# Window attention on one core: score matmuls in two halves, one value matmul for two windows, VectorE's query and key product ahead of the minima, earlier token split

## What was changed

- The values' product takes 128 rows (two windows of 64 keys) in one matmul, over a copy of the transposed probabilities that has zeros off the two windows' blocks: 16 matmuls in the program for 32. Its output shares a bank with the values alone; the transposes get a bank of their own, and wait no longer for the copy of the mixed values.
- That copy of the transposed probabilities is made by two engines, 64 partitions each: ScalarE where it was, VectorE behind the minima.
- The scores of a step come in two halves: windows 0 and 1 first, then transposes and sums of squares, then windows 2 and 3.
- VectorE's product with the norms stands ahead of the two minima.
- Token split: ScalarE's part first in its step, GpSimd's ahead of the normalisation.

```diff
+        probs_t = sb("s2_probs_t", [P, 2, NT, HPG, 2, WIN])
...
# gpsimd step
+                if p == XS_STEP and s < NSEQ - 1:
+                    tokens_rest(s + 1)
                 if live(s, p, LAG_SCORE, first):
                     normalise(0)
                     normalise(1)
-                if p == XS_STEP and s < NSEQ - 1:
-                    tokens_rest(s + 1)
...
# scalar step
-                    nc.scalar.activation(probs_t[:, :, :, :, :].rearrange("p e t h q -> p (e t h q)"), tr_bank, ACT.Copy)\
-                      .then_inc(S["pt_done"], 1)
+                    nc.scalar.activation(probs_t[0:KEYS, :, :, :, 0, :].rearrange("p e t h q -> p (e t h) q"),
+                                         tr_bank[0:KEYS, :].rearrange("p (n q) -> p n q", q=WIN), ACT.Copy)\
+                      .then_inc(S["pt_first"], 1)
...
+                if p == XS_STEP and s < NSEQ - 1:
+                    tokens_high(s + 1)
                 if ln and p == LN_STEP + 2:
                     inverse_std(f)
...
-                if p == XS_STEP and s < NSEQ - 1:
-                    tokens_high(s + 1)
...
# vector step
-                if score:
-                    least(0)
-                    least(1)
                 if norm:
                     m = n - LAG_NORM
                     dve.wait_ge(S["inv_done"], m + 1)
                     dve.wait_ge(S["add_done"], 2 * m + 2)
...
                     write_qk(p).then_inc(S["norm_done"], 1)
+                if score:
+                    least(0)
+                    least(1)
+                if live(s, p, LAG_VALUE, first):
+                    m = n - LAG_VALUE
+                    if not (first and p == LAG_VALUE):
+                        dve.wait_ge(S["pv_done"], m)
+                    dve.wait_ge(S["tr_done"], m + 1)
+                    nc.vector.tensor_copy(probs_t[KEYS:P, :, :, :, 1, :].rearrange("p e t h q -> p (e t h) q"),
+                                          tr_bank[KEYS:P, :].rearrange("p (n q) -> p n q", q=WIN))\
+                      .then_inc(S["pt_second"], 1)
...
# tensor step
+                    scores(range(0, NT))
                 if live(s, p, LAG_VALUE, first):
                     transposes()
...
                     last.then_inc(S["ss_done"], 1)
+                if live(s, p, LAG_SCORE, first):
+                    scores(range(NT, NW))
...
-                    pe.wait_ge(S["pt_done"], m + 1)
+                    pe.wait_ge(S["pt_first"], m + 1)
+                    pe.wait_ge(S["pt_second"], m + 1)
...
+                                for h in range(2):
+                                    head = 2 * pair + h
+                                    at = ((quad % 2) * HPG + head) * HD
+                                    last = nc.tensor.matmul(
+                                        mixed[HD * h:HD * (h + 1), pair, t, :, e, :],
+                                        v[:, cols, (half * NT + t) * 2 + e, at:at + HD],
+                                        probs_t[:, e, t, (head + e) % HPG, :, :], start=True, stop=True,
+                                        tile_position=(0, HD * h))
```

More of the change, by code:

```diff
@@ L600, in build_stage2 @@
         proj_ps = st.enter_context(nc.psum_tensor("s2_proj", [P, 2, 2, TOKS], F32))
[L601 to L606, removed]
+        bank = [st.enter_context(nc.psum_tensor(f"s2_bank{i}", [P, 512], F32)) for i in range(2, 8)]
+        ss_bank, score_bank, tr_bank, vy_bank, wo_bank = bank[0], bank[1:3], bank[3], bank[4], bank[5]
         up_bank = [tuple(proj_ps[:, i, :, :].rearrange("p a t -> p (a t)") for i in range(2)),
-                   (score_bank[0][:, :], score_bank[1][:, :]), (tr_bank, vy_bank)]
+                   (score_bank[0][:, :], score_bank[1][:, :]), (tr_bank[:, :], vy_bank[:, :])]
         w_high = sb("s2_w_high", [P, QUADS * 4 * P + INNER], F32R)
@@ L649, in build_stage2 @@
         probs = sb("s2_probs", [P, 2, 2, NW, KEYS])
-        probs_t = sb("s2_probs_t", [P, 2, NT, HPG, WIN])
+        probs_t = sb("s2_probs_t", [P, 2, NT, HPG, 2, WIN])
         y = sb("s2_y", [P, 2, 2, TOKS])
@@ L665, in build_stage2 @@
                  "add_done ss_done guard_done log_done inv_done norm_done score_done max_done exp_done "
-                 "rden_done probs_done tr_done pt_done v_mm v_done v_moved0 v_moved1 v_moved2 v_moved3 pv_inputs pv_done y_done wo_done attn_res "
+                 "rden_done probs_done tr_done pt_first pt_second v_mm v_done v_moved0 v_moved1 v_moved2 v_moved3 pv_done y_done wo_done attn_res "
                  "xf_in f_mean f_xc f_sq f_var f_log f_rstd f_xn f_xa f_up f_gate f_hid f_down ffn_res "
@@ L792, in _ @@
             pool.memset(qk[:, :, :, :, 0:WIN].rearrange("p a i c t -> p (a i c) t"), 0.0).then_inc(S["zeroed"], 1)
+            pool.memset(probs_t[:, :, :, :, :, :].rearrange("p e t h a q -> p (e t h a q)"), 0.0).then_inc(S["consts"], 1)
             pool.memset(mean_w[:, :], 1.0 / DIM).then_inc(S["consts"], 1)
@@ L795, in _ @@
             pool.memset(ln_shift[:, :], 0.5 * float(np.log(LN_SCALE))).then_inc(S["consts"], 1)
-            pool.wait_ge(S["consts"], 3)
+            pool.wait_ge(S["consts"], 4)
             def step(l, s, p, first):
@@ L865, in _ @@
         def _(act):
-            act.wait_ge(S["consts"], 3)
+            act.wait_ge(S["consts"], 4)
             def centred_square(f):
@@ L922, in step @@
                     act.wait_ge(S["v_mm"], n + 1)
-                    nc.scalar.activation(v[:, p // TILES, 2 * (p % TILES), :], vy_bank, ACT.Copy)\
+                    nc.scalar.activation(v[:, p // TILES, 2 * (p % TILES), :], vy_bank[:, :], ACT.Copy)\
                       .then_inc(S["v_done"], 1)
@@ L941, in step @@
                         act.wait_ge(S["wo_done"], m - 1)
[L942 to L945, removed]
+                    nc.scalar.activation(y[:, place(p, LAG_VALUE)[2], :, :],
+                                         vy_bank[:, :].rearrange("p (a t) -> p a t", a=2), ACT.Copy)\
                       .then_inc(S["y_done"], 1)
@@ L988, in _ @@
               .then_inc(S["cast"], 1)
-            dve.wait_ge(S["consts"], 3)
+            dve.wait_ge(S["consts"], 4)
             dve.wait_ge(S["cast"], 2)
@@ L1119, in _ @@
             pe.wait_ge(S["const_in"], 48)
-            pe.wait_ge(S["consts"], 3)
+            pe.wait_ge(S["consts"], 4)
             pe.wait_ge(S["cast"], 2)
@@ L1146, in transposes @@
                     if not (first and p == LAG_VALUE):
-                        pe.wait_ge(S["pt_done"], m)
-                        pe.wait_ge(S["y_done"], m)
+                        pe.wait_ge(S["pt_first"], m)
+                        pe.wait_ge(S["pt_second"], m)
                     for e in range(2):
@@ L1153, in transposes, with scores @@
                     last.then_inc(S["tr_done"], 1)
-                if live(s, p, LAG_SCORE, first):
-                    m = n - LAG_SCORE
+                def scores(windows):
                     quad, half, par = place(p, LAG_SCORE)
[L1158 to L1166, removed]
+                    for w in windows:
                         for c in range(2):
@@ L1178, in step @@
                                         last.then_inc(S["score_done"], 1)
+                if live(s, p, LAG_SCORE, first):
+                    m = n - LAG_SCORE
+                    quad, half, par = place(p, LAG_SCORE)
+                    pe.wait_ge(S["norm_done"], m + 1)
+                    if not (first and p == LAG_SCORE):
+                        pe.wait_ge(S["exp_done"], 2 * m)
+                    for e in range(2):
+                        nc.tensor.matmul(score_bank[e][:, 0:NW * KEYS], ident_b[:, :], band_b[:, 1 if half or e else 0, :],
+                                         start=True, stop=False, skip_group_check=True)
+                    scores(range(0, NT))
                 if live(s, p, LAG_VALUE, first):
@@ L1203, in step @@
                     toks, cols = slice(p % TILES * P, (p % TILES + 1) * P), slice(p // TILES * (INNER // 2), (p // TILES + 1) * (INNER // 2))
-                    nc.tensor.matmul(vy_bank, xs_high[:, s % 2, toks], wv[0][:, cols], start=True, stop=False)
-                    nc.tensor.matmul(vy_bank, xs_high[:, s % 2, toks], wv[1][:, cols], start=False, stop=False)
-                    nc.tensor.matmul(vy_bank, xs_rest[:, s % 2, toks], wv[0][:, cols], start=False, stop=True)\
+                    nc.tensor.matmul(vy_bank[:, :], xs_high[:, s % 2, toks], wv[0][:, cols], start=True, stop=False)
+                    nc.tensor.matmul(vy_bank[:, :], xs_high[:, s % 2, toks], wv[1][:, cols], start=False, stop=False)
+                    nc.tensor.matmul(vy_bank[:, :], xs_rest[:, s % 2, toks], wv[0][:, cols], start=False, stop=True)\
                       .then_inc(S["v_mm"], 1)
@@ L1232, in step @@
                         pe.wait_ge(S[f"v_moved{t}"], 32 * of + 32)
-                    pe.sem_inc(S["pv_inputs"], 1)
```

(1 more changed line is left out.)

## The computation

```python
def attn_layer(x, Wqkv, qs, ksc, Wo):        # 16 heads of 64
    q, k, v = split_heads(x @ Wqkv)
    q = l2norm(q) * qs
    k = l2norm(k) * ksc
    q = q * cos * scale + rotate_half(q) * sin * scale
    k = k * cos / scale + rotate_half(k) * sin / scale
    return local_attention(q, k, v) @ Wo     # windows of 32

def local_attention(q, k, v):                # a window looks at itself and the one before it: 64 keys
    sim = einsum('bhwie,bhwje->bhwij', bq, bk2) * 8
    sim = where(mask, -max, sim)
    return einsum('bhwij,bhwje->bhwie', softmax(sim, -1), bv2)

for i in range(6):
    x = attn_layer(shift_tokens(x), ...) + x
    x = ffn_layer(shift_tokens(x), ...) + x
```

## Baseline

| what | value |
|---|---|
| time, median of three | 4470.26 us |
| profiled execution: its own time, its span | 4469.34 us, 4467.4 us |
| mean granted clock of TensorE | 0.977 |
| busy share PE, DVE, ACT, POOL | 89%, 67%, 70%, 62% |
| chain that ended last | PE 55%, issue 13%, POOL 11%, DVE 3%, ACT 1% |
| score matmuls (L1172) | x49152, 626.5 us busy; PE idle ahead of them 145.8 us, 144.7 of it "issue" |
| sums of squares (L1193) | x1536, 428.6 us busy; idle ahead 126.9 us, 123.1 of it for POOL L826 |
| probabilities times values (L1245) | x24576, 64x64 tiles, 440.5 us busy |
| minima (L1023) | x768, mean 419 ns |
| product with the norms (L786) | x384, mean 1772 ns |
| products with cosine, sine (L1077, L1082) | x384 each, mean 1225 and 1215 ns |
| copy of transposed probabilities (L893) | 128x512, x384, mean 599 ns |

### Its profile

How to read it: one execution, slowest core, us unless ns; L and a number is a source line. 1 busy time by engine, 2 the same in 40 slices (tenths; PEclk the granted TensorE clock), 3 DMA queues, 4 the chain that set the end, 5 groups by cost and what they waited for, 6 DMA issues and landing times.

```text
span 4467.4 us, 213887 instructions
## 1 busy us (share of the span) xinstructions
PE 3989.5 (89%) x91104; PEld 3089.1 (69%) x91104; DVE 2987.1 (67%) x4910; ACT 3119.9 (70%) x10376; POOL 2763.5 (62%) x2582
## 2 busy tenths in 40 slices
PE   6888885999998999989999989999899999899998
PEld 3555554777757777757777567777477776577784
DVE  6788774677746776657767557667467765577664
ACT  5877784777746777747777567777477776577774
POOL 4667675666636676546766466666366665566661
PEclk9999997999999999999999999999999999999999
DMA  0000002111111111111111111111111111111110
GB/s 33 2 2 2 2 2 67 42 42 42 44 49 39 44 44 41 39 50 42 44 41 42 47 42 47 40 41 39 52 42 41 42 41 57 33 44 42 44 39 27
DMA packets 100282, 168.87 MB, mean 38 GB/s; under 512 B 26224, under 2 KB 33648, under 8 KB 99056
## 3 DMA queue, kind: packets, MB, share of 16 engines
q1 hardware_dynamic: 99312, 154.89, 11.7%
HBM read 26.13 MB, written 2.10 MB: 6 GB/s over the span
## 4 chain that ended last, share of the span: by engine, by line
PE 55%; issue 13%; POOL 11%; DVE 3%; ACT 1%; POOLq 0%; DMA 0%; SPq 0%; DVEq 0%; ACTq 0%
PE s_bank L1172 10%; PE s_mix L1245 7%; PE s_bank L1258 7%; PE s_bank L1193 6%; POOL s_rotated L804 5%; POOL s_sq L826 4%; PE s_mix L1152 4%; PE s_proj L1217 3%; PE s_proj L1218 3%; PE s_proj L1219 3%; POOL s_probs L813 2%; DVE s_qk L786 2%; PE s_mix L1205 2%; PE s_mix L1204 2%; PE s_mix L1206 2%
## 5 line engine op out<-in xcount | busy, mean ns | idle before, releaser
L804 POOL TENSOR_TENSOR s_rotated<-s_rotated,s_by_sin 128x512 f32<-128x512 f32 x768 | 1161.2, 1533 | 377.2 <-DVE s_by_sin L1082 377.2
L902 ACT ACTIVATE s_probs<-s_bank,s_neg_max 128x64 f32<-128x64 f32 x3072 | 931.8, 335 | 11.6 <-DVE s_neg_max L1023 11.6
L813 POOL TENSOR_TENSOR s_probs<-s_probs,s_rden 128x256 f32<-128x256 f32 x768 | 497.0, 648 | 567.1 <-DVE s_rden L1030 563.8
L1172 PE MATMUL s_bank<-s_qk 32*32 32x64 f32 x49152 | 626.5, 223 | 145.8 <-issue 144.7
L1172 PEld LDWEIGHTS s_bank<-s_qk 32*32 32x32 f32 x49152 | 525.0, 103 | 266.0 <-issue 264.6
L902 ACT ACTIVATION_READ_ACCUMULATOR s_probs<-s_bank,s_neg_max 128x1 f32 x3072 | 704.3, 229 | 0.0
L893 ACT ACTIVATE s_probs_t<-s_mix 128x512 f32<-128x512 f32 x384 | 229.9, 599 | 666.3 <-PE s_mix L1152 666.3
L1077 DVE TENSOR_TENSOR s_rotated<-s_proj,s_cos 128x1024 f32<-128x1024 f32 x384 | 470.3, 1225 | 328.0 <-ACT s_sq L934 328.0
L786 DVE TENSOR_TENSOR s_qk<-s_rotated,s_inv_norm 128x1024 f32<-128x1024 f32 x384 | 680.5, 1772 | 0.0
L826 POOL TENSOR_TENSOR s_sq<-s_sq 128x512 f32<-128x512 f32 x384 | 511.1, 1331 | 85.1 <-ACT s_sq L934 61.6
L1193 PE MATMUL s_bank<-s_sq,s_same_head 128*128 128x256 f32 x1536 | 428.6, 403 | 126.9 <-POOL s_sq L826 123.1
(11 more groups left out here) (120 smaller groups left out, 8140.7 us busy)
## 6 DMA issues: line engine op xcount, KB each, us to landing
s_v<-s_v SPq DMA_DIRECT2D x384, 192.0 KB, 2.5
s_v<-s_v SPq DMA_DIRECT2D x384, 64.0 KB, 3.5
s_qk<-f_wqk SPq DMA_DIRECT2D x6, 1024.0 KB, 5.5
s_xs_raw<-u SPq DMA_DIRECT2D x48, 128.0 KB
s_xf<-u SPq DMA_DIRECT2D x48, 128.0 KB, 2.3
s_xs_raw<-u SPq DMA_DIRECT2D x48, 127.8 KB
s_xf<-u SPq DMA_DIRECT2D x48, 127.8 KB, 2.6
s_qk<-f_wv SPq DMA_DIRECT2D x6, 512.0 KB, 6.0
```

The lines of the kernel that those rows point to most:

```text
L804: nc.gpsimd.tensor_tensor(rotated[:, par, :, half, :], rotated[:, par, :, half, :], by_sin[:, :, 1 - half, :], (ALU.subtract, ALU.add)[half])\
L813: nc.gpsimd.tensor_tensor(part, part, by, ALU.mult).then_inc(S["probs_done"], 1)
L902: last = nc.scalar.activation(probs[:, par, h, b, :], score_bank[h][:, b * KEYS:(b + 1) * KEYS], ACT.Exp, scale=-1.0, bias=neg_max[:, par, ...
L1172: last = nc.tensor.matmul(score_bank[e][to:to + WIN, w * KEYS:(w + 1) * KEYS], qk[rows, quad % 2, 0, c, WIN + at:WIN + at + WIN], qk[rows, ...
```

## Measured

Change in run time: -1.0%.

The changed kernel takes 4428.19 us (median; 4422.8 to 4434.9), the kernel before beside it 4475.48 us. The ratio is 0.9896, with a 95% interval of 0.9868 to 0.9923: 47 us, or 1.0%, faster. The prediction had said 4504 us and slower.

The account below looks back on a forecast made before the run. TensorE bounds the kernel before; after it, a loop through VectorE and ScalarE of 8.5 us a step. Sum: 134 + 80 - 160 = +54 us, less some 20 for issue gaps: 4504 us, 8 times in 10 between 4400 and 4590.

Parts of the forecast that it names:

- TensorE sets the step before: Kernel before the change: TensorE, 89% busy and in order, sets the step; a plain step is some 8.15 us.
- The split gives 160 us, 3.8 us in each of 42 steps: Token split moved to where ScalarE and GpSimd stand idle: 3.8 us back in each of 42 split steps, 160 us.
- A new loop through VectorE and ScalarE sets the step: Minima behind the product with the norms, sine product, squares and exponentials, which wait for the minima: 8.5 us a step.
- The loop is 8.5 us, so plain steps grow by 0.35 us, 134 us in all: VectorE-ScalarE loop, product put at 1.77 to 1.83 us: 0.35 us more in each of 384 steps, 134 us.
- The residual add, the centring and its square cost 80 us in the loop, 1.9 us a sequence: Three operations once a sequence, about 0.6 us each, now also in the loop: 42 times 1.9 us, 80 us.
- The halved scores hide the squares' sum: Scores of a step in two halves: they hide the squares' sum; no separate size given.
- TensorE's shorter work no longer counts: TensorE gets fewer instructions and issue gaps, but with the 8.5 us loop setting the step this no longer counts.
- The way to the other side: VectorE's product and hand-overs overlap better, loop 8.2 us, rare operations half hidden, split's gain stands: about 4370 us; faster 0.27.

Follow-up runs that it names:

- the fastest kernel: The changed kernel with scores in one piece and VectorE's product behind the minima and the half copy: 4176.53 us, ratio to before 0.9339.

## Afterwards

### Why the prediction was wrong

The change is 1.0% faster, 4428 us for 4475, and the prediction said 0.8% slower. The main cause of the measured gain is the earlier token split: put alone on the kernel before, it gave 4347 us, 129 us less, and with nothing but the split put back the changed kernel took 4653 us. The one value matmul for two windows, with its banks and the shared copy, is worth 171 us more, 4177 us, where the other two parts are absent. These two parts give most of the gain back: the product with the norms ahead of the minima costs 202 us (4379) and the scores in halves another 49 (4428).

- *TensorE sets the step before.* Right. Its intervals are 8.0 to 8.3 us in plain steps, and with the split alone TensorE and its issue gaps made 80% of the chain.
- *The split gives 160 us, 3.8 us in each of 42 steps.* Right in kind, too large: the run of the split alone gave 129 us. Between before and the change the steps with a split lost 2.7 us 36 times and 3.2 six times, 117 us. The rows from which 3.8 us were read lie in a step with more than the wait in it: behind a wait of 2.40 us TensorE ran for 3.4 us at a granted clock of 0.50. Steps with such a stretch took 11.78 us, 3.7 above a plain one, but 16 others with a split only 9.62. The prediction had no term for the clock, which by an estimate (half of the 113 us at the lower level) is some 55 us of what the split gives.
- *A new loop through VectorE and ScalarE sets the step.* Right. Exponentials, squares, cosine, sine, product and minimum follow each other without slack, ScalarE waits 624.8 us for the minima, and plain steps take 7.77 us with the scores in halves or in one piece.
- *The loop is 8.5 us, so plain steps grow by 0.35 us, 134 us in all.* Here the prediction failed. The loop is 7.77 us, and plain steps shrink by 0.3. The term that was mis-sized is the product: it was put in at 1.77 to 1.83 us, the time of rows in which it had waited inside its record for GpSimd's rotation. Behind the sine product it starts 0.16 us ahead of the rotation and takes 1.22 us, and the minima start 1.13 us after it. The members that the prediction added came to 8.6 us; of the 0.86 us between that and 7.77 this one is 0.67 (1.80 less 1.13), 0.13 is the cosine and sine products. With the loop at 8.5 us the plain steps and the first sequences would have cost some 76 us (0.35 us in 216 steps); they gave 44 back. This turned the sign of the sum.
- *The residual add, the centring and its square cost 80 us in the loop, 1.9 us a sequence.* Right in kind, far too small. The three intervals are 1.29, 2.07 and 0.93 us longer than the loop, 4.3 us a sequence, 180 us. When the residual add or the centring stands ahead of it, the product starts inside the rotation again and takes 1.9 us, which is 0.7 us twice a sequence that the sum had not; and 1.1 us are the halves' doing, since with the scores in one piece the last interval fell from 8.70 to 7.83 us and the one before it from 9.84 to 9.59.
- *The halved scores hide the squares' sum.* Wrong. They put that sum ahead of the minima instead, and cost 49 us, and 294 us where the product stands behind the minima.
- *TensorE's shorter work no longer counts.* Right for the largest part: the value matmul with its banks and copy is worth 171 us with the product behind the minima (4347 to 4177), and 67 with the product in front (4446 to 4379), where it shortens plain steps to about the loop's 7.77 us and no further.

That 4428 us lies as near to the forecast as it does is partly luck, as the misses have different signs. With the product at 1.13 us and every other term left as it stood the sum would have said about 4250 us (an estimate: the loop at 7.83 us, 0.32 us less in 384 steps). The loop too long by 0.7 us and the three operations too short by 2.4 us a sequence nearly cancel in their three intervals: the two terms together make 124 us there, measured were 117.

The way to the other side that the prediction named, a loop of 8.2 us by better overlap on VectorE, the three operations half hidden and the split's gain, about 4370 us, had the sign and not the reason. The loop was shorter still because the product no longer waited for GpSimd, and the three operations were not hidden. The reason was in the trace before, where the product took 1.22 us whenever GpSimd was idle:

```
product with the norms, 384 in each trace, by whether a GpSimd record is under way at its start
before    under way 372: 1.22 / 1.85 / 2.35 us (least, median, most)    idle  12: 1.22 / 1.22 / 1.22
changed   under way  84: 1.91 / 1.92 / 1.92 us                         idle 300: 1.21 / 1.22 / 1.23
```

What stays open: the value matmul, its separate banks and the copy by two engines were taken as one part, so their 171 us aren't divided. With this part the idle time ahead of the score matmuls falls from 155.2 to 19.8 us; that it does so because TensorE has fewer instructions (78816 matmuls for 91104) fits but was only argued, and the separate banks are a rival that no run tested alone. How much of the split's gain is the wait and how much the clock was estimated and not measured apart.

### What to carry to other kernels

Before an operation is moved, close every loop from step to step through the new order, and price its members by their records when nothing else holds them up; a duration that contains a wait for another engine is not a price. Then run the parts of a bundled change one at a time: here one of four parts gave more than the whole, and two parts without the other two gave 6.6% where all four gave 1.0%. What a part is worth depends on the others: the product put behind the minima gave 202 us with the scores in one piece and cost 42 with the scores in halves, where a second loop was waiting. So an operation with slack belongs behind what others wait for, even if it becomes longer there (1.95 us in the mean for 1.37, in the fastest kernel), once no other loop is closed by the order that this leaves. And look at the granted clock behind a long wait of TensorE: a wait can cost more than its own length.

### What the runs showed of the hardware

VectorE's product of two operands in SBUF and GpSimd's products don't run at the same time. In the changed kernel's plain step the product starts at 2028.57 and takes its bare 1.22 us, and the two rotations that GpSimd issues at 2028.73 take 3.45 us for the 2.50 that they take undisturbed: longer by 0.95, close to what is left of the product (1.06). After the residual add it is the other way round:

```profile
2044.44 0.68 DVE L1033 TENSOR_TENSOR u<-s_bank,u 128x512 f32<-128x512 f32 x1
2044.60 3.50 POOL L802 TENSOR_TENSOR s_rotated<-s_rotated,s_by_sin 128x512 f32<-128x512 f32 x2 [1.11 <-DVE s_by_sin L1087]
...
2045.04 1.91 DVE L783 TENSOR_TENSOR s_qk<-s_rotated,s_inv_norm 128x1024 f32<-128x1024 f32 x1
```

The product starts 0.44 us into the first rotation and takes 0.69 us longer. The record includes that wait, with no idle time ahead of it. In the trace before there are 303 products that start with more than 0.15 us left of the GpSimd operation under way: each one's record is what is left plus 1.08 us (1.077 to 1.086), so all but some 0.14 us of the bare 1.22 comes behind the other's end. The Trainium skill states this as an exclusive lock and not a shared bandwidth on the page "SBUF — State Buffer", section "SBUF: two separate sides": the shared pair of ports is held for a whole instruction, and a VectorE operation takes part when it has two inputs in SBUF, against a GpSimd operation that reads SBUF. The 303 records agree. By that rule the products with cosine and sine, whose first input lies in PSUM, should not be touched, and the trace agrees: they take 1224 and 1215 ns in the mean in the changed kernel, though GpSimd's sum of squares runs beside them in every step.

The value product in half as many matmuls, of 128 rows and 64 columns for 64 and 32, takes TensorE the same time, 443.4 us for 440.5. What changed with them is in the idle time "issue" ahead of the score matmuls: 19.2 us in the fastest kernel for 153.8 with the split alone.

TensorE's granted clock falls to its lower level (0.50, 1.2 for 2.4 GHz) behind some waits of TensorE. In the kernel before it fell in 26 of 42 steps with a token split, in one of them behind a wait of 2.40 us for GpSimd, for 3.4 us; with the split at the end of the step in the changed kernel it fell in all 42, behind a wait of 4.50 us in the one shown, and four matmuls took 2.08 us for 1.03. With the split moved on the kernel before it fell in none of them.
